# Inverse root as one power on GpSimd, and a rotation in three operations, in an attention block on eight cores

### What does this kernel compute?

```python
def reference(x, wq, wk, wv, wo, w_real, w_imag, bias):
    xn = (x - mean(x)) / sqrt(var(x) + 1e-5)
    q, k, v = heads(xn @ wq, 16), heads(xn @ wk, 4), heads(xn @ wv, 4)
    q, k = rope(q), rope(k)                  # t1*cos - t2*sin, t1*sin + t2*cos
    scores = where(causal, einsum('bshd,bthd->bhst', q, k) / sqrt(16), -inf)
    o = einsum('bhst,bthd->bshd', softmax(scores), v)
    y = real(ifft(fft(x) @ (w_real + 1j * w_imag))) + bias
    return x + o.reshape(2, 2048, 256) @ wo + y
```

### Which lines change?

The inverse root of the variance is one power with the exponent -0.5 on GpSimd for each chunk, in place of a square root on ScalarE and five operations on VectorE for each of three groups. The rotation takes three operations of full height: ScalarE copies the projected halves swapped, and the cosine product reads PSUM. The sine table is loaded with its halves swapped, in three DMAs per chunk in place of one. The low part of the row maxima is made on GpSimd, in two buffers. Some tiles of `b` are paired (`B`): both head halves by one release and one exponential. The sums of the last two steps are copied by VectorE. The limit in the mask also takes a maximum with zero. `PLAN` and `BANKS` are new strings.

```diff
     PLAN = (
-        "SrNXttSkrRLuNmmmmXtSSarNataukXRaTsXavtttHkLRFtbbbbammmmkaabHsbbpabpaapuabLapabRbmbbmmabamsHdbbabLbba"
...
+        "STNXStNXtkRLSOuttkmRmNmvXmuHLavaamatmFmmstSaakaRNbbHdXaabbdbbaabbtstaaaLkaRBppppbabBmmasmabbmaapbbap"
...
-    ROOTS = ((0, 1), (1, 2), (2, NC))
+    ROOTS = tuple((c, c + 1) for c in range(NC))
...
-            if letter in "SNR" or letter == "X" and job[1] < LATE:
+            if letter in "SR" or letter == "X" and job[1] < LATE:
                 dve.append(job)
-            if letter in "rTH":
+            if letter in "TH":
                 act.append(job)
...
-            if letter in "FM" or letter == "X" and job[1] >= LATE:
+            if letter in "NFMO" or letter == "X" and job[1] >= LATE:
                 pool.append(job)
...
                 dve.append(("max", job[1]))
+                pool.append(("max", job[1]))
...
             if kind == "pv" and job[1] + 1 in BEGIN:
-                act.append(("sums", unit_at(job[1])[0]))
+                n = unit_at(job[1])[0]
+                (dve if n in SUMS_DVE else act).append(("sums", n))
...
             def load_turns(c):
-                sp.dma_start(turns[:, c, :, :], rope[:, c, :, :]).then_inc(turns_in[c], 16)
+                sp.dma_start(turns[:, c, 0, :], rope[:, c, 0, :]).then_inc(turns_in[c], 16)
+                for h in range(2):
+                    sp.dma_start(turns[h * HALF:(h + 1) * HALF, c, 1, :], rope[(1 - h) * HALF:(2 - h) * HALF, c, 1, :]).then_inc(turns_in[c], 16)
...
+            def inverse_roots(k):
+
+                first, last = ROOTS[k]
+                span = slice(first * CT, last * CT)
+                pool.wait_ge(S["power_made"], 1)
+                pool.wait_ge(S["var_ready"], last)
+                nc.gpsimd.tensor_tensor(rstd[:, span], var[:, span], power[:, span], ALU.pow).then_inc(S["rstd_ready"], 1)
...
+            def low_shift(n):
+
+                pool.wait_ge(S["shift_hi"], n + 1)
+                nc.gpsimd.tensor_tensor(shift_parts(n)[:, 1], by_region(n), shift_parts(n)[:, 0].bitcast(fp32), ALU.subtract).then_inc(S["shift_lo"], 1)
...
-                nc.gpsimd.tensor_scalar(span, span, FINITE, None, ALU.min).then_inc(S["limited"], 1)
+                nc.gpsimd.tensor_scalar(span, span, FINITE, 0.0, ALU.min, ALU.max).then_inc(S["limited"], 1)
...
             def copy_kq(job):
                 c = job[1]
-                nc.scalar.activation(kq[:, c, :], full(job), ACT.Copy).then_inc(S["s_free"], 1)
+                bank = full(job)
+                nc.scalar.activation(kq[0:HALF, c, :], bank[HALF:P, :], ACT.Copy)
+                nc.scalar.activation(kq[HALF:P, c, :], bank[0:HALF, :], ACT.Copy).then_inc(S["s_free"], 1)
...
+            def exps_both(job):
+                g = job[1]
+                n, u = unit_at(g)
+                w = R * (QB - b_tiles(step_of(n)[1])[u][1])
+                act.wait_ge(S["s_full"], S_AT[job] + 1)
+                slot_free(g)
+                nc.scalar.activation(prob_slot(g)[:, :, 0:w], both_banks(job)[:, :, 0:w], ACT.Exp).then_inc(S["s_free"], 1)
...
-            def roots(k):
-                first, last = ROOTS[k]
-                span = slice(first * CT, last * CT)
-                act.wait_ge(S["var_ready"], last)
-                nc.scalar.activation(std[:, span], var[:, span], ACT.Sqrt).then_inc(S["std_ready"], 1)
...
-            def newton(k):
...
-                nc.vector.reciprocal(tmp[:, span], std[:, span]).then_inc(S["newton"], 1)
...
-                nc.vector.tensor_tensor(tmp2[:, span], tmp[:, span], tmp[:, span], ALU.mult).then_inc(S["newton"], 1)
...
-                nc.vector.tensor_tensor(tmp2[:, span], tmp2[:, span], var[:, span], ALU.mult).then_inc(S["newton"], 1)
...
-                nc.vector.tensor_scalar(tmp2[:, span], tmp2[:, span], -0.5, 1.5, ALU.mult, ALU.add).then_inc(S["newton"], 1)
...
-                nc.vector.tensor_tensor(rstd[:, span], tmp[:, span], tmp2[:, span], ALU.mult).then_inc(S["newton"], 1)
...
-                nc.vector.tensor_tensor(o[0:HALF], kq[HALF:P, c, :], turns[HALF:P, c, 1, :], ALU.mult).then_inc(S["turned"], 1)
-                nc.vector.tensor_tensor(o[HALF:P], kq[0:HALF, c, :], turns[0:HALF, c, 1, :], ALU.mult).then_inc(S["turned"], 1)
-                nc.vector.tensor_tensor(a, kq[:, c, :], turns[:, c, 0, :], ALU.mult).then_inc(S["turned"], 1)
-                dve.wait_ge(S["turned"], 3 * c + 3)
+                nc.vector.tensor_tensor(a, bank_at(("qk", c)), turns[:, c, 0, :], ALU.mult).then_inc(S["turned"], 1)
+                nc.vector.tensor_tensor(o, kq[:, c, :], turns[:, c, 1, :], ALU.mult).then_inc(S["turned"], 1)
+                dve.wait_ge(S["turned"], 2 * c + 2)
                 nc.vector.tensor_tensor(a, a, o, ALU.add).then_inc(S["summed"], 1)
...
-                nc.vector.tensor_copy(parts[:, 0], by_region).then_inc(S["spart_ready"], 1)
-                dve.wait_ge(S["spart_ready"], 2 * n + 1)
-                nc.vector.tensor_tensor(parts[:, 1], by_region, parts[:, 0].bitcast(fp32), ALU.subtract).then_inc(S["spart_ready"], 1)
+                if n >= 2:
+                    dve.wait_ge(S["s_full"], S_AT["sh", n - 2] + 1)
+                nc.vector.tensor_copy(shift_parts(n)[:, 0], by_region(n)).then_inc(S["shift_hi"], 1)
...
+            def score_both(job):
...
+                two = both_banks(job)
+                w = QB - s0
+                for h in range(2):
+                    last = mm(two[:, h, 0:R * w], k_st[half(h), p, t * P:(t + 1) * P], q_st[half(h), p, b * CT + s0 // QT:(b + 1) * CT, :, :].rearrange("j t r q -> j (t r q)"),
+                              start=True, stop=True)
+                last.then_inc(S["s_full"], 1)
```

More of the change, by code:

```diff
@@ L44, in attention_fourier_block @@
     SHARED = 7
-    WARM_AGAIN = 4
     SPARE = 6
     LATE = 3
+    SUMS_DVE = (6, 7)
     HI_ACT = (1, 2, 3)
@@ L53, in attention_fourier_block @@
     PLAN = (
-        "SrNXttSkrRLuNmmmmXtSSarNataukXRaTsXavtttHkLRFtbbbbammmmkaabHsbbpabpaapuabLapabRbmbbmmabamsHdbbabLbba"
[L55 to L58, removed]
+        "STNXStNXtkRLSOuttkmRmNmvXmuHLavaamatmFmmstSaakaRNbbHdXaabbdbbaabbtstaaaLkaRBppppbabBmmasmabbmaapbbap"
+        "bbppeBaBHpaaLseubbappaBbapppbbabamMmevmaBauabbabppabbbpsmabbappabbppbbabpabBabebabbappBabaeseaabbppb"
+        "aBpppaBbappbbapbabbapbbabppbabbabpbavebabbbpBabbppesabbppbbabbppbbabbppabbappbbapbbabpbBaeppaBappBab"
+        "pbbabbapbaBBeseBBBppppbbpBbbBppppbbBBeeppeBBbbeebbppBBbbepppppBBBpppppppeeee"
     )
     BANKS = (
[L61 to L64, removed]
+        "0123456013245016234560162345623014562301256340341256304301234560123451263405346056120341256340125601"
+        "3456234014056123405612340561234056123405612340120560534601256340123456012340561205345601234562013465"
+        "2015623456012345601234562013645230162345620153456230145236014562301456201345623014256340123456013456"
+        "1203456012345601234560123456012345601234560123450612345601234560123456"
     )
@@ L140, in decode @@
             "L": [("low", c) for c in range(NC)],
-            "w": [("warm", k) for k in range(PLAN.count("w"))],
-            "r": [("root", k) for k in range(len(ROOTS))],
+            "O": [("tables",)],
             "T": [("table",)],
@@ L158, in decode @@
         for letter in PLAN:
-            job = jobs[letter].pop(0)
+            job = jobs["b" if letter == "B" else letter].pop(0)
+            if letter == "B":
+                jobs["b"].pop(0)
+                job = ("both", job[1])
             kind = job[0]
-            if letter in "tkuvmabpsedw":
+            done_s = len(set(s_at.values()))
+            if letter in "tkuvmabBpsed":
                 pe.append(job)
@@ L166, in decode @@
                 take(job, 1)
-            elif letter == "a":
+            elif letter in "aB":
                 take(job, PAIRS)
             if kind in ("t", "qk", "vT", "v", "ks", "qs", "b", "sh", "onT"):
-                s_at[job] = len(s_at)
+                s_at[job] = done_s
+                act.append(job)
+            if kind == "both":
+                s_at["b", job[1], 0] = s_at["b", job[1], 1] = s_at[job] = done_s
                 act.append(job)
@@ L186, in decode @@
                 dve.append(("max", job[1]))
-            if kind == "b" and job[2] == 1:
+                pool.append(("max", job[1]))
+            if kind == "both" or kind == "b" and job[2] == 1:
                 n, u = unit_at(job[1])
@@ L250, in attention_fourier_block @@
         stat = sb("stat", [P, NC * CT, 2], fp32)
-        std = sb("std", [P, NC * CT], fp32)
         var = sb("var", [P, NC * CT], fp32)
+        power = sb("power", [P, NC * CT], fp32)
         rstd = sb("rstd", [P, NC * CT], fp32)
-        tmp = sb("tmp", [P, NC * CT], fp32)
         scrap = sb("scrap", [P, 1], fp32)
-        tmp2 = sb("tmp2", [P, NC * CT], fp32)
         pmax = sb("pmax", [P, STEPS, 2, CT, 8], fp32)
-        smax = sb("smax", [P, 2 * CT], fp32)
-        spart = sb("spart", [P, 4 * CT], f32r)
```

(108 more changed lines are left out.)

### What did one profiled run look like?

One profiled execution on the slowest core, in us unless ns is written; L12 is line 12 of the kernel. 1 busy time (PEld: TensorE's weight loads), 2 busy tenths in 40 slices (PEclk: granted clock), 3 DMA queues, 4 the chain that ended last, 5 costly groups with the idle time before them and its releaser, 6 DMA issues.

```text
span 157.3 us, 4961 instructions; the slowest of 8 cores (156.1 to 157.3 us)
## 1 busy us (share of the span) xinstructions
PE 142.6 (91%) x2052; PEld 102.0 (65%) x2052; DVE 121.2 (77%) x202; ACT 102.5 (65%) x241; POOL 71.7 (46%) x95
## 2 busy tenths in 40 slices
PE   6957297799999979899999999999999999999982
PEld 6924384577557847567756677677757678777860
DVE  3485999999999999999999999999988992020011
ACT  3022162669628547877478868848687989999930
POOL 7402003969695849948704920195007800392000
PEclk9999959999999999999999999999999999999998
DMA  4899997100000000000000001000010000001000
GB/s 141 211 278 305 294 309 183 44 6 0 0 4 4 1 1 4 1 7 0 4 2 4 0 0 40 8 0 4 0 40 0 4 0 6 4 0 40 4 0 33
DMA packets 6438, 7.82 MB, mean 50 GB/s; under 512 B 912, under 2 KB 5648, under 8 KB 6416
## 3 DMA queue, kind: packets, MB, share of 16 engines
q1 hardware_dynamic: 6416, 7.51, 16.2%
HBM read 6.92 MB, written 0.52 MB: 47 GB/s over the span
## 4 chain that ended last, share of the span: by engine, by line
PE 57%; DVE 32%; issue 4%; DMA 3%; ACT 2%; SPq 0%; DVEq 0%
PE psO L840 20%; PE ps L824 13%; DVE pmax L622 11%; PE ps L808 10%; DMA x_sb<-x_keys 3%; PE ps L894 3%; DVE pmax L618 3%; PE ps L885 2%; DVE x_sb L583 2%; DVE bn L555 2%; DVE turn L595 2%; DVE turn L596 2%; DVE turn L594 2%; DVE turn L598 2%; PE ps L881 1%
## 5 line engine op out<-in xcount | busy, mean ns | idle before, releaser
L622 DVE TENSOR_REDUCE pmax<-ps 128x2 f32<-128x1024 f32 (+1 forms) x64 | 70.8, 1150 | 2.3 <-PE ps L808 1.6
L487 ACT ACTIVATE prob<-ps 128x512 f32<-128x512 f32 (+3 forms) x72 | 35.4, 569 | 5.4 <-PE ps L824 5.1
L808 PE MATMUL ps<-k_st,q_st 64*128 64x512 f32 (+3 forms) x160 | 35.5, 434 | 0.8 <-DVE pmax L622 0.6
L824 PE MATMUL ps<-q_st,k_st 64*128 64x512 f32 (+3 forms) x160 | 35.4, 405 | 0.7 <-DVE pmax L622 0.7
L411 POOL TENSOR_SCALAR x_sb<-x_sb 128x256 f32<-128x256 f32 x12 | 10.6, 883 | 33.9 <-ACT x_sb L487 33.8
L487 ACT ACTIVATE x_sb<-ps 128x512 f32<-128x512 f32 (+3 forms) x48 | 22.6, 567 | 4.8 <-PE ps L824 4.7
L824 PEld LDWEIGHTS ps<-q_st,k_st 64*128 64x128 f32 x160 | 19.3, 185 | 8.4 <-issue 3.3
L808 PEld LDWEIGHTS ps<-k_st,q_st 64*128 64x128 f32 x160 | 16.6, 190 | 9.5 <-DVE pmax L622 3.5
L487 ACT ACTIVATE turns<-ps 128x512 f32<-128x512 f32 (+3 forms) x40 | 17.0, 495 | 3.5 <-PE ps L824 3.5
L840 PE MATMUL psO<-prob,v_sb 128*17 128x128 f32 (+3 forms) x576 | 18.8, 264 | 0.0
L840 PEld LDWEIGHTS psO<-prob,v_sb 128*17 128x17 f32 x576 | 13.3, 97 | 3.1 <-issue 2.1
(11 more groups left out here) (93 smaller groups left out, 227.9 us busy)
## 6 DMA issues: line engine op xcount, KB each, us to landing
turns<-rope SPq DMA_DIRECT2D x4, 512.0 KB, 10.0
x_sb<-x_keys SPq DMA_DIRECT2D x3, 512.0 KB, 9.1
w<-w_freq SPq DMA_DIRECT2D x1, 516.0 KB, 10.7
x_sb<-x_keys SPq DMA_DIRECT2D x2, 256.0 KB, 3.9
dft_sb<-dft SPq DMA_DIRECT2D x1, 512.0 KB, 10.8
xo<-x_own SPq DMA_DIRECT2D x1, 512.0 KB, 13.9
out_rows<-xo SPq DMA_DIRECT2D x4, 128.0 KB, 1.7
wq_sb<-wq SPq DMA_DIRECT2D x1, 256.0 KB, 5.0
```

The source lines that it names most:

```text
L487: nc.scalar.activation(prob_slot(g)[:, h, 0:w], bank[:, 0:w], ACT.Exp).then_inc(S["s_free"], 1)
L622: nc.vector.reduce_max(flat[:, :, at], two[:, :, 0:w], AX.X).then_inc(S["a_free"], 1)
L808: last = mm(two[:, h, at:at + w], q_st[half(h), p, b * CT + t, :, :].rearrange("j r q -> j (r q)"), k_st[half(h), p, first:first + w], sta ...
L824: mm(bank[:, 0:R * w], k_st[half(h), p, t * P:(t + 1) * P], q_st[half(h), p, b * CT + s0 // QT:(b + 1) * CT, :, :].rearrange("j t r q -> j ...
```

### How fast was the old version?

| | before |
|---|---|
| median of three runs | 158.89 us |
| the profiled execution, its own time | 159.22 us |
| its span, slowest core | 157.3 us |
| spans of the eight cores | 156.1 to 157.3 us |
| granted clock of TensorE, mean of a core | 0.977 to 0.986 |
| TensorE busy | 142.6 us (91%) |
| VectorE busy | 121.2 us (77%) |
| ScalarE busy | 102.5 us (65%) |
| GpSimd busy | 71.7 us (46%) |
| chain that ended last, by engine | PE 57%, DVE 32%, issue 4%, DMA 3%, ACT 2% |

### What was expected?

VectorE was taken to bound the kernel until about 64 us, TensorE after. Of some 6 us off VectorE early, 4 to 5 reach the end: 158.9 - 4.5 = 154.4 us, between 151.0 and 158.6.

### Faster or slower?

The edit saved 4.1% of the run time.

The changed kernel takes 152.46 us (median of six runs, 151.65 to 153.46) against 158.96 us of the kernel before in the same measurement: a ratio of 0.9587, with a 95% interval of 0.9533 to 0.9642. That is 6.5 us less. The profiled execution took 151.65 us, with a span of 149.9 us on its slowest core.

The account below looks back on a forecast made before the run.

Parts of the forecast that it names:

- VectorE's early work sets the end: Before about 64 us the waits run mostly over VectorE; taking 6 to 6.5 us off it there starts the TensorE stretch earlier.
- That the relief works by itself: Of some 6 us taken off VectorE early, 4 to 5 reach the end, as TensorE, nearly full from 60 us, keeps its work.
- The size of the relief: Off VectorE: Newton steps about 2.5 us, one half-height product per rotation 3 us, eight low shift parts at 0.23 us; about 7.3 us.
- The limit on GpSimd: GpSimd's mask limits were taken at 976 ns each, with the low shift part waiting among them.
- The power in the first chunk: One GpSimd power replaces a square root and five short steps (7.70 to 8.91 us), a gain of about 0.5 us.
- The way to a slower end: Low shift parts queue behind GpSimd masks, larger ScalarE copies hold banks, TensorE starves eight times about 1 us: 161 us; slower 0.15.

### Why was the prediction right in the time and short in the cause?

The measured time lies in the forecast range (154.4 us, 151.0 to 158.6), on the side of a larger gain. The main cause as measured: VectorE's work falls by 8.2 us, and the new order turns that into 6 more maxima by 62 us and a last maximum 8.2 us earlier; the end follows. Counted on TensorE, whose 2052 matmuls are the same, its idle time falls from 14.7 to 9.4 us of the span, 3.1 us of that before 28 us and 1.7 us from 28 to 62 us. The lighter VectorE and the order are both needed. The operations of the change in the old order (the pairs out, the last two sums on ScalarE, and one more ScalarE copy) took 160.07 us (ratio 1.0029), and the new order with VectorE's old operations took 166.71 us (1.0414). That the time came within 2 us of the forecast is in part luck, as the sum held neither the order nor the limit on GpSimd.

- **VectorE's early work sets the end.** The prediction said that what is taken off VectorE before 64 us lets the TensorE stretch begin earlier. This held in the new order: with the Newton steps put back alone (and with them a second table load on ScalarE) the kernel took 157.94 us, with the four-operation rotation alone 157.49 us. In each of the nine kernels whose last maximum was timed, changed or not, the last matmul starts 24.1 to 25.4 us after it.
- **That the relief works by itself.** This step failed. The prediction priced no order; it let 4 to 5 of some 6 us reach the end, with no condition on the order. With these operations in the old order, VectorE stood idle for 8.9 us between 28 and 62 us on the slowest core (5.9 to 6.7 us on the four cores with an unbroken granted clock of 1.00), waiting for scores, for ScalarE's copies and for a high part, and the gain was zero. That the kernel before kept VectorE busy for 33.2 of those 34 us did not mean that the next piece of work was ready sooner.
- **The size of the relief.** Forecast 7.3 us off VectorE in all, measured 8.2 us. The rotation was undersized: 3 us forecast, 13.0 to 8.7 us by its lines. The sums of the last two steps came onto VectorE (0.8 us), late, and not on the chain that ended last.
- **The limit on GpSimd.** The prediction took limits of 976 ns on GpSimd as given. A second operation in them, a maximum with zero, made them 0.40 to 0.44 us, 15 us less on GpSimd. With the one-operation limit put back the kernel took 157.00 us, so this is 3.6 us of the 6.5 as the changed kernel stands, the term that the sum lacked.
- **The power in the first chunk.** A gain of 0.5 us was forecast. From the end of the variance to the first norm the kernel before takes 1.28 us (7.67 to 8.95), the changed one 1.23 us (5.78 to 7.01): the power alone is 1.02 us. What it buys here is VectorE's time, not latency.
- **The way to a slower end** was low shift parts that queue behind masks on GpSimd. In the changed kernel six of the eight started within 0.1 us of the end of their high part, the others 0.22 and 0.61 us after it; each takes 0.20 us. The short limit has a part in that: with the one-operation limit put back, four of them started 0.6 to 1.5 us late.

The parts do not add. Undone one at a time, the order (ratio 1.0029 against 0.9587, 7 us), the Newton steps (4.9 us), the rotation (4.3 us) and the limit (3.6 us) cost some 20 us, three times the gain. A reading that fits, and that only the run with the limit back shows outright, is that whichever engine is slowed becomes the limit: from 40 to 60 us VectorE, GpSimd and TensorE are busy for 19.37, 16.09 and 19.46 of 20 us. Why the new order feeds VectorE better was read from the traces and not isolated: in the changed kernel TensorE transposes and projects the second chunk while the first chunk is rotated and its low part made, where before it waited 3.85 us; the second chunk's norm starts at 13.60 us in place of 19.27 us, and its rotation at 20.99 us in place of 31.38 us.

### What carries over to other kernels?

Work taken off the engine that fills a stretch (here VectorE, 19.66 of 20 us) can be worth nothing while every queue keeps an order made for the heavier engine: here 8 us less VectorE work gave a ratio of 1.0029 in the old order and 0.9587 in the new one. Time the operations and the order each alone before crediting either. A mark that the end follows at a nearly constant distance (here the last maximum, 24.1 to 25.4 us ahead of the last matmul in nine kernels) tells at once whether a change acted ahead of it or behind it. Undo parts one by one, and do not add what they cost.

### What did the hardware show that was not expected?

GpSimd's minimum against one constant on 128 x 256 float32 takes 0.84 to 0.92 us, and the same with a second operation, a maximum with zero, 0.40 to 0.48 us; this held in either order, with nothing else changed in the kernel. GpSimd's power on 128 x 4 elements takes 1.02 us, and a subtraction on 128 x 8 takes 0.20 us.

A VectorE product took 1.8 times its time beside GpSimd. The timeline of the kernel before (start, duration):

```profile
52.05 0.73 POOL L415 TENSOR_TENSOR prob<-prob,const_sb 128x256 f32<-128x256 f32 x1
...
15.03 0.69 DVE L595 TENSOR_TENSOR turn<-kq,turns 64x512 f32<-64x512 f32 x1
...
52.09 1.23 DVE L595 TENSOR_TENSOR turn<-kq,turns 64x512 f32<-64x512 f32 x1
```

The same operation takes 0.69 us with GpSimd silent, and 1.23 us when a GpSimd multiply of 0.73 us had begun 0.04 us ahead of it. The Trainium skill ("SBUF — State Buffer", section "SBUF: two separate sides") says that a VectorE operation with two SBUF inputs and a GpSimd operation that reads SBUF take a shared pair of ports by an exclusive lock, the later one waiting. The trace agrees in kind: the product lost 0.54 us, of the 0.69 us in which the multiply still ran. In the changed kernel the order is the other way round. The sine product, which also reads two SBUF operands, started at 35.40 us and kept 0.68 us, and a GpSimd multiply that started 0.20 us behind it took 1.06 us in place of 0.73. The cosine product, which reads one operand from PSUM, ran at 34.80 us beside a GpSimd limit (35.12 us), and both kept their times, 0.68 and 0.40 us.

TensorE's granted clock fell where TensorE had waited. In the kernel before it stood idle for 3.9 to 4.4 us, by core, ahead of the first spreading (up to 18.5 us on the profiled core); from 20 to 28 us the granted clock is 0.79 to 0.93 on the eight cores, so part of that stretch ran at 1.2 GHz and not at 2.4. In the changed kernel the longest wait between 8 and 28 us on the profiled core is 1.4 us, and from 20 to 28 us the clock is 1.00 on all eight; from 10 to 20 us it is 1.00 on seven, and 0.83 on the profiled one. From 28 to 62 us it is 1.00 on all eight cores in both kernels. How much of the gain the clock is was not isolated.
